# Half-size units in a one-core kernel that multiplies by one 8192x8192 matrix seven times

## What was changed

A unit becomes one tile of 128 vector rows: 512 KB, 4 KB in each partition, 8 units per block and 27 slots instead of 13. Every place in the order that named quarters of a block still stands at the same quarter; the squared use follows two small units later instead of one large one. The row sums are kept over 1024 columns, so that the addition of the two halves (`row_fold`) is gone. The layout of `adj` in HBM and the order of the vectors' tiles follow.

```diff
-NQ = 4
+NQ = NT
-SLOTS = 13
+SLOTS = 27
+def quarters(*which):
+    return [q for c in which for q in range(c * NQ // 4, (c + 1) * NQ // 4)]
...
-    block("own", 0, 0, (0,))
+    block("own", 0, 0, quarters(0))
...
+LAG = 2
 def twice(unit, k, s, u, q):
     unit("shared", k, s, u, q)
-    if q > 0:
-        unit("again", k, s, u, q - 1)
-    elif u > 0:
-        unit("again", k, s, u - 1, NQ - 1)
-    elif s > 1:
-        unit("again", k, s - 1, s - 2, NQ - 1)
+    q -= LAG
+    if q < 0:
+        q, u = q + NQ, u - 1
+    if u < 0:
+        s, u = s - 1, s - 2
+    if s > 0:
+        unit("again", k, s, u, q)
...
-        slots = sb("slots", [P, SLOTS, 2, SW])
+        slots = sb("slots", [P, SLOTS, SW])
-        row_fold = sb("row_fold", [P, SW])
...
-                sp.dma_start(slot.rearrange("p b i -> p (b i)"),
-                             adj[(row * T + col) * NQ + q]).then_inc(landed, 16)
+                sp.dma_start(slot, adj[(row * T + col) * NQ + q]).then_inc(landed, 16)
...
-                for b in range(2):
-                    cols = slice(b * BANK + q * P, b * BANK + (q + 1) * P)
-                    nc.gpsimd.tensor_tensor(slot[:, b, cols], slot[:, b, cols], ident[:, :],
-                                            ALU.add).then_inc(eye_added, 1)
+                t, c = divmod(q, 2)
+                cols = slice(c * BANK + t * P, c * BANK + (t + 1) * P)
+                nc.gpsimd.tensor_tensor(slot[:, cols], slot[:, cols], ident[:, :],
+                                        ALU.add).then_inc(eye_added, 1)
...
-                for b in range(2):
-                    for g in roles(kind, k):
-                        first = opens and b == 0 and not (g == 0 and k == 1 and s == 1)
-                        for i in range(NI):
...
+                for g in roles(kind, k):
+                    for i in range(NI):
+                        last = nc.tensor.matmul(
+                            to[i * D:(i + 1) * D, g, :], vecs[:, (k - 1 + g) % 2, col * NT + q, :],
+                            slot[:, i * BANK:(i + 1) * BANK],
...
-                nc.vector.tensor_tensor(row_sums[:, :, :], first, slot, ALU.add).then_inc(
+                nc.vector.tensor_tensor(row_sums[:, :], first, slot, ALU.add).then_inc(
...
-                nc.vector.tensor_tensor(row_fold[:, :], row_sums[:, 0], row_sums[:, 1],
-                                        ALU.add).then_inc(rows_folded, 1)
-                dve.wait_ge(rows_folded, s + 1)
-                nc.vector.transpose(folded_rows, row_fold[:, :]).then_inc(rows_squared, 1)
+                if s == T:
+                    dve.wait_ge(vec_ready, strips_before(4, 0) + 1)
+                nc.vector.transpose(folded_rows, row_sums[:, :]).then_inc(rows_squared, 1)
```

More of the change, by code:

```diff
@@ L47, in first_sweep @@
         turn(1, j)
-    block("own", 0, 0, (0,))
+    block("own", 0, 0, quarters(0))
     turn(1, 0)
-    block("own", 0, 0, (1, 2, 3))
+    block("own", 0, 0, quarters(1, 2, 3))
     for s in range(1, T):
@@ L54, in first_sweep @@
         if s == 1:
-            block("alone", 1, T - 1, (0,))
+            block("alone", 1, T - 1, quarters(0))
             post(1, 0)
-            block("alone", 1, T - 1, (1, 2, 3))
+            block("alone", 1, T - 1, quarters(1, 2, 3))
             block("shared", 1, 0)
@@ L61, in first_sweep @@
         else:
-            block("shared", s, 0, (0, 1))
+            block("shared", s, 0, quarters(0, 1))
             post(1, s - 1)
-            block("shared", s, 0, (2, 3))
+            block("shared", s, 0, quarters(2, 3))
             lefts = lefts[1:]
@@ L87, in some @@
             unit("diag", k, d, d, q)
-    some(T - 3, (0,))
+    some(T - 3, quarters(0))
     if k in TWICE:
-        unit("again", k, T - 1, T - 2, NQ - 1)
+        for q in range(NQ - LAG, NQ):
+            unit("again", k, T - 1, T - 2, q)
     post(k, T - 1)
-    some(T - 3, (1, 2, 3))
-    some(T - 2, (0, 1))
+    some(T - 3, quarters(1, 2, 3))
+    some(T - 2, quarters(0, 1))
     some(T - 1, range(NQ))
@@ L97, in between @@
         turn(2, 0)
-    some(T - 2, (2, 3))
+    some(T - 2, quarters(2, 3))
     post(k + 1, 0)
     some(T - 4, range(NQ))
+LAG = 2
 def twice(unit, k, s, u, q):
     unit("shared", k, s, u, q)
-    if q > 0:
-        unit("again", k, s, u, q - 1)
-    elif u > 0:
-        unit("again", k, s, u - 1, NQ - 1)
-    elif s > 1:
-        unit("again", k, s - 1, s - 2, NQ - 1)
+    q -= LAG
[5 more added lines that the diff above has]
+        unit("again", k, s, u, q)
 def middle_sweep(T, k, unit, post, turn, degrees):
@@ L122, in middle_sweep @@
                     unit("shared", k, s, u, q)
-                if s > 1 and u == 0 and q == 0:
+                if s > 1 and u == 0 and q == NQ // 4 - 1:
                     post(k, s - 1)
@@ L157, in last_sweeps @@
                 block("lower", n - 1, s - 1)
-    block("lower", T - 4, T - 2, (0,))
-    unit("again", 6, T - 1, T - 2, NQ - 1)
-    block("lower", T - 4, T - 2, (1,))
+    block("lower", T - 4, T - 2, quarters(0))
+    for q in range(NQ - LAG, NQ):
+        unit("again", 6, T - 1, T - 2, q)
+    block("lower", T - 4, T - 2, quarters(1))
     post(6, T - 1)
-    block("lower", T - 4, T - 2, (2, 3))
+    block("lower", T - 4, T - 2, quarters(2, 3))
     block("lower", T - 3, T - 2)
-    block("diag", T - 2, T - 2, (0, 1))
+    block("diag", T - 2, T - 2, quarters(0, 1))
     block("lower", 0, T - 1)
-    block("diag", T - 2, T - 2, (2, 3))
+    block("diag", T - 2, T - 2, quarters(2, 3))
     for r in range(1, T - 1):
@@ L314, in graph_layers @@
         unused = partial[:, 1].rearrange("p s (t d) -> p (s t) d", d=D)
[L315 to L318, removed]
+        unused_2 = vecs[:, 1]
         weights = sb("weights", [P, SWEEPS + 2, P])
@@ L344, in graph_layers @@
         rows_added = sem("rows_added")
-        rows_folded = sem("rows_folded")
         rows_squared = sem("rows_squared")
@@ L403, in _ @@
                 elif slot_no[key] == ROWS:
-                    sp.wait_ge(rows_folded, T + 1)
-                sp.dma_start(slot.rearrange("p b i -> p (b i)"),
-                             adj[(row * T + col) * NQ + q]).then_inc(landed, 16)
+                    sp.wait_ge(rows_squared, T + 1)
+                sp.dma_start(slot, adj[(row * T + col) * NQ + q]).then_inc(landed, 16)
         @block.gpsimd
@@ L455, in _ @@
                 act.wait_ge(mean_ready, n)
-                by_tile(n, ACT.Square, x_squared, lambda t: unused_2[t], bias=neg_mean, accum_out=x_dev)
+                by_tile(n, ACT.Square, x_squared, lambda t: unused_2[:, t, :], bias=neg_mean, accum_out=x_dev)
                 act.wait_ge(scale_ready, n)
@@ L558, in shared @@
                     pe.wait_ge(landed, count)
-                for b in range(2):
-                    for g in roles(kind, k):
-                        first = opens and b == 0 and not (g == 0 and k == 1 and s == 1)
-                        for i in range(NI):
[L563 to L568, removed]
+                for g in roles(kind, k):
[3 more added lines that the diff above has]
+                            slot[:, i * BANK:(i + 1) * BANK],
+                            start=opens and not (g == 0 and k == 1 and s == 1),
+                            stop=closes and not (g == 0 and k == 1), skip_group_check=True)
                 last.then_inc(unit_done, 1)
@@ L579, in single @@
                 elif key in eye_no:
-                    upto(eye_added, 2 * eye_no[key] + 2)
+                    upto(eye_added, eye_no[key] + 1)
                 elif load_of(key) == key:
                     pe.wait_ge(landed, count)
[L583 to L588, removed]
+                for i in range(NI):
+                    last = nc.tensor.matmul(
+                        bank[i * D:(i + 1) * D, :], vecs[:, (k - 1) % 2, col * NT + q, :],
+                        slot[:, i * BANK:(i + 1) * BANK], start=opens, stop=closes,
+                        skip_group_check=True)
                 last.then_inc(unit_done, 1)
@@ L819, in add_rows @@
                 after(dve, rows_added, rows_at[key] - 1)
-                first = row_sums[:, :, :]
+                first = row_sums[:, :]
                 if n == 1:
@@ L823, in add_rows @@
                     dve.wait_ge(landed, count)
-                    after(dve, rows_folded, (key[2] if key[1] == 1 else T))
-                nc.vector.tensor_tensor(row_sums[:, :, :], first, slot, ALU.add).then_inc(
+                    after(dve, rows_squared, (key[2] if key[1] == 1 else T))
+                nc.vector.tensor_tensor(row_sums[:, :], first, slot, ALU.add).then_inc(
                     rows_added, 1)
@@ L974 @@
     a["x_rows"] = np.ascontiguousarray(
-        np.asarray(x).reshape(t, 2, NQ, P, D).transpose(3, 0, 2, 1, 4)).reshape(P, n // P, D)
+        np.asarray(x).reshape(t, 2, NQ // 2, P, D).transpose(3, 0, 2, 1, 4)).reshape(P, n // P, D)
     a["adj_units"] = np.ascontiguousarray(
```

(6 more changed lines are left out.)

## The program it belongs to

```python
h = relu(layernorm(x)); x = x + L0(h)   # twice: h = tanh(concat([adj @ h, h]) @ W[k])
h = relu(layernorm(x)); x = x + L1(h)   # 1 - 0.1 h - 0.01 sum(h * (adj @ h), 1)
h = relu(layernorm(x)); x = x + L2(h)   # three times: h = ((adj * adj) @ h) @ W.T + b
h = relu(layernorm(x)); x = x + L3(h)   # a = adj + I; deg = a.sum(1); dinv = deg ** -0.5
                                        # ((dinv[:, None] * a * dinv[None, :]) @ h) @ W
```

## Where the time went without the edit

| | |
|---|---|
| median of 3 runs | 3219.59 us (3219.23 to 3219.85) |
| profiled execution | 3220.34 us, span 3218.5 us |
| TensorE busy | 3166.2 us (98%), granted clock 1.00 |
| VectorE, ScalarE busy | 988.7 us (31%), 1114.0 us (35%) |
| L563 (two-sweep units), 10752 instructions | 2325.9 us busy, 0.216 us each |
| L585 (one-sweep units), 3584 instructions | 801.2 us busy |
| L825 VectorE addition of row sums, 247 of 128x2048 | 566.1 us busy |
| L417 GpSimd identity, 64 of 128x128 | 28.1 us busy, 460 ns each |
| loads of `adj` | 1100 of 1024 KB, median 7.6 us from issue to landing |
| HBM read | 1156.35 MB, 360 GB/s over the span |

### One profiled run, no edit

How to read it: one execution, slowest core, us unless ns; L and a number is a source line. 1 busy time by engine, 2 the same in 40 slices (tenths; PEclk the granted TensorE clock), 3 DMA queues, 4 the chain that set the end, 5 groups by cost and what they waited for, 6 DMA issues and landing times.

```text
span 3218.5 us, 35429 instructions
## 1 busy us (share of the span) xinstructions
PE 3166.2 (98%) x15458; PEld 1187.0 (37%) x15458; DVE 988.7 (31%) x1525; ACT 1114.0 (35%) x888; POOL 28.3 (1%) x68
## 2 busy tenths in 40 slices
PE   6999999999999999999999999999999999999998
PEld 2333444444333333333334444444444433333332
DVE  2799899752211455211110000000000231110112
ACT  6000000000000005555586655576665443333320
POOL 0000000000000000000000000000000000000000
PEclk9999999999999999999999999999999999999999
DMA  9999999889888889988899988899888999999998
GB/s 405 421 414 421 417 414 364 327 300 365 331 329 322 295 329 397 336 328 329 305 384 348 352 329 303 316 391 352 329 330 304 367 396 400 406 405 404 404 393 365
DMA packets 160715, 1160.78 MB, mean 361 GB/s; under 512 B 17840, under 2 KB 18224, under 8 KB 19632
## 3 DMA queue, kind: packets, MB, share of 16 engines
q1 hardware_dynamic: 158544, 1153.77, 92.1%
q10 hardware_dynamic: 2016, 4.75, 0.4%
HBM read 1156.35 MB, written 2.10 MB: 360 GB/s over the span
## 4 chain that ended last, share of the span: by engine, by line
PE 91%; DMA 5%; DVE 3%; issue 0%; ACT 0%; SPq 0%; POOL 0%; DVEq 0%; POOLq 0%
PE shared_ps L563 71%; PE sum_ps L585 13%; DMA slots<-adj_units 5%; PE shared_ps L585 5%; DVE slots L825 3%; PE post_ps L661 1%; PE post_ps L657 0%; PE turn_ps L624 0%; ACT slots L509 0%; DVE scratch L737 0%; DVE resid L739 0%; SPq L405 0%; POOL slots L417 0%; DVE scratch L836 0%; DVE row_fold L833 0%
## 5 line engine op out<-in xcount | busy, mean ns | idle before, releaser
L563 PE MATMUL shared_ps<-slots,vecs 128*64 128x512 f32 x10752 | 2325.9, 592 | 2.5 <-DMA slots<-adj_units 1.8
L563 PEld LDWEIGHTS shared_ps<-slots,vecs 128*64 128x64 f32 x10752 | 846.6, 137 | 1443.5 <-issue 1437.2
L509 ACT ACTIVATE slots<-slots 128x2048 f32<-128x2048 f32 x544 | 1033.4, 1908 | 886.2 <-PE shared_ps L563 550.9
L825 DVE TENSOR_TENSOR slots<-slots 128x2048 f32<-128x2048 f32 x247 | 566.1, 2292 | 69.3 <-DMA slots<-adj_units 49.3
L585 PE MATMUL sum_ps<-slots,vecs 128*64 128x512 f32 x2080 | 459.7, 593 | 4.9 <-DMA slots<-adj_units 4.9
L585 PE MATMUL shared_ps<-slots,vecs 128*64 128x512 f32 x1504 | 341.5, 598 | 39.4 <-DMA slots<-adj_units 35.8
L803 DVE TENSOR_TENSOR sum_sb<-shared_ps,partial 128x512 f32<-128x512 f32 x35 | 24.2, 691 | 1158.6 <-PE shared_ps L563 1158.6
L585 PEld LDWEIGHTS sum_ps<-slots,vecs 128*64 128x64 f32 x2080 | 157.3, 137 | 287.5 <-issue 275.2
L795 DVE TENSOR_TENSOR partial<-sum_ps,partial 128x512 f32<-128x512 f32 x59 | 40.8, 691 | 641.9 <-PE sum_ps L585 411.8
L585 PEld LDWEIGHTS shared_ps<-slots,vecs 128*64 128x64 f32 x1504 | 114.2, 137 | 252.7 <-issue 171.3
L467 ACT ACTIVATE partial<-shared_ps 128x512 f32<-128x512 f32 x7 | 4.2, 598 | 427.7 <-PE shared_ps L563 427.7
(11 more groups left out here) (70 smaller groups left out, 442.5 us busy)
## 6 DMA issues: line engine op xcount, KB each, us to landing
slots<-adj_units SPq DMA_DIRECT2D x1100, 1024.0 KB, 7.6
out_rows<-resid ACTq DMA_DIRECT2D x8, 256.0 KB, 7.1
resid<-x_rows ACTq DMA_DIRECT2D x1, 1536.0 KB, 10.5
weights<-w_pairs ACTq DMA_DIRECT2D x1, 576.0 KB, 8.8
resid<-x_rows SPq DMA_DIRECT2D x1, 256.0 KB, 4.1
resid<-x_rows ACTq DMA_DIRECT2D x1, 256.0 KB, 4.3
bias_sb<-bias_rows ACTq DMA_DIRECT2D x1, 96.0 KB, 13.3
ident<-eye ACTq DMA_DIRECT2D x1, 64.0 KB, 12.7
```

The lines of the kernel that those rows point to most:

```text
L509: nc.scalar.activation(slot, slot, ACT.Square).then_inc(squared, 1)
L563: last = nc.tensor.matmul(to[i * D:(i + 1) * D, g, :], vecs[:, (k - 1 + g) % 2, col * NT + 2 * q + b, :], slot[:, b, i * BANK:(i + 1) * BA ...
L825: nc.vector.tensor_tensor(row_sums[:, :, :], first, slot, ALU.add).then_inc(rows_added, 1)
```

## On the chip

Change in run time: +0.16%.

The kernel with half-size units takes 3225.22 us (median of 20 runs, 3224.42 to 3225.72) against 3219.83 us before (20 runs, 3218.59 to 3221.43): a ratio of 1.0016, 95% interval 1.001 to 1.0023. It is 5.4 us slower, 0.17%. The profiled spans are 3223.6 and 3218.5 us, 5.1 us apart.

What follows compares the result with a forecast made beforehand. TensorE was taken to bound almost everywhere, transfers in the first sweep and last 60 us. Finer hand-overs -3, VectorE +2, transfers +7 and last sweeps +3 made about +9 us: 3228 us, between 3211 and 3246.

Steps and rivals of the forecast that it cites:

- +9 us: Whole kernel: the terms -3, +2, +7 and +3 summed to about this much extra time, giving 3228 us.
- rows of 4 KB lose 1 to 4% of the rate: Where DMA engines are full: assumed rate loss from shorter rows, 3 to 13 us, with no trace row pricing it.
- the assumed 320 us: First sweep: the stretch with full DMA engines over which the 1 to 4% rate loss was taken.
- 27 slots should hide most of VectorE's lag: VectorE becomes as slow as the loads, a unit going from 2.29 to 2.45 us; slots hide most, leaving 0 to 4 us.
- the +2 of the sum: VectorE's term: the part of its lag from smaller additions that slots do not hide, from a range of 0 to 4 us.
- The price of an addition: VectorE's row sums: 2292 ns over 2048 elements, 1224 ns over 1024.
- the transfers (+7): Where DMA engines are full: the term for 4 KB rows moving slower, from a range of 3 to 13 us.
- The +3 us for slower transfers in the last sweeps: Last sweeps: slower 4 KB rows allowed 0 to 6 us, since buffers cover part.
- 2 to 4 us in all: Gain from halved hand-overs, once where the first sweep stops being bound by loads and once at the end; -3 in the sum.

## Looking back

### Why the prediction was right in its time and in part wrong in its reasons

The main cause: in the first part of the first sweep TensorE waits for loads (up to 256 us before the change, 346 us after it), and the loads depend on two things: the rate of the DMA engines, and VectorE, which has to add a unit into the row sums before its slot is free. The change slowed both. One MB (2^20 bytes) of the matrix takes the DMA engines 2.56 us instead of 2.49 with rows of 4 KB (409 and 421 GB/s), and VectorE 2.66 us instead of 2.39 with twice the additions. The fifth of the eight strips of that sweep (a strip is one eighth of its result) ends 6.3 us later. With loads of 8 KB rows put back it still ended 5.2 us later, with half of VectorE's additions left out 4.0 us later, and with both 1.7 us earlier than before the change; that last kernel took 3217.57 us beside 3219.67 for the kernel before, where the change itself took 3225.22. So the two costs overlap: while one is there, taking the other away gives back 1.1 us (the rows) or 2.2 us (the additions) of the 6.3. The last kernel also has less work for VectorE than the old one and 1 MB more of slots for loads, so a small third cost is not excluded.

- The forecast was 3228 us, 3211 to 3246, with 0.45 for slower by over 0.2% and 0.35 for within 0.2%. Measured: 3225.22 us, slower by 0.17%, with an interval of 0.1 to 0.23%. Direction and range hold, and of the two likelier classes the second came, with an interval that reaches into the first. The range says little: it went from 9 us faster to 26 us slower. That +9 us came as near as this to +5.4 is partly luck, since a term that was too small (VectorE) and a sum that ignored the overlap worked against each other.
- The forecast that the transfers bind in the first sweep and that rows of 4 KB lose 1 to 4% of the rate, 3 to 13 us, held. The rate fell from 421 to 409 GB/s, 2.9%, and with only the loads split in the old kernel the first sweep lost 5.3 us. That is less than the 9.3 us that 2.9% of the assumed 320 us would be; the stretch was read too long, since the old kernel's TensorE waits for its last load of that sweep at 256 us and not at 330. The Trainium skill, page "DMA: Bandwidth & Descriptors", section "iDMA fabric — 4 AXI ports for 8 engines, asymmetric across TPBs", lists a load stream of 1 MiB loads with 4 KiB rows, issued from SyncE, at 408.7 GB/s; the old kernel with such loads agrees, at 409.
- The step that failed was that 27 slots should hide most of VectorE's lag, for 0 to 4 us. With nothing but the additions split in the old kernel, the time was 3224.72 us, 4.9 us more, and the sweep lost 4.7 us, nearly as much as by the rows. Beside the slower loads the additions cost 2.2 us, which looks like the +2 of the sum, but it is small because the two losses overlap and not because slots hid the lag. The slots put the loss off and did not take it away: in that run the first two strips ended within 0.2 us of the old times, and the third came 4.6 us late; after it TensorE is the slowest and next to nothing more is lost. The price of an addition was read well (1224 ns forecast, 1225 measured). The gap between dependent additions was named but not priced: 0.10 us, twice per MB instead of once, so that a MB costs VectorE 2.66 us where 2.45 was forecast. The Trainium skill, page "VectorE: DVE Perf Modes", section "The TRN2 errata — SBUF-src ops pay a fixed extra latency per instruction", says that such operations are slower by a cost that is fixed for each instruction. The rows fit that: a line through 1225 ns for 1024 elements and 2292 ns for 2048 leaves 158 ns for none.
- The hint was in the old profile. The chain that ended last runs over VectorE's additions for 29.7% of the stretch from 80 to 420 us, some 100 us, and in SyncE's waits 187 us of the first sweep were waits for VectorE to free a slot. An engine that is already in the chain at 2.39 us beside 2.49 has little room for 11% more. The chain of the changed kernel has no addition in it and 31.9% of loads: it names the slower transfers alone, and only the run with half of the additions shows that VectorE still costs 2.2 us there.
- The sum added the transfers (+7) and VectorE (+2). Side by side they are not a sum: the old kernel lost 5.3 us by the rows alone and 4.7 us by the additions alone, and the change, with both, 6.3 us.
- The +3 us for slower transfers in the last sweeps was not there where it was looked for: TensorE has no wait for loads from 346 us to about 3160 us. In the last 65 us, where it waits for loads again, the old kernel with split loads lost 2.1 us more (read at VectorE's additions of the outputs, it was 5.3 us behind the old kernel at the first and 7.4 at the last), while the changed kernel lost nothing (5.2 us, then 4.7). There the smaller unit pays what was forecast for it: about 2.5 us, and some 0.9 us at the end of the first strip (1.3 us late where the split loads alone were 2.2). The estimate had been 2 to 4 us in all.
- Not foreseen: 1.1 us come back between the sweeps. Twice TensorE had waited for ScalarE to square a large unit, 0.39 us on record at the first place; after the change there is no such wait. With the 0.2 us that a wait hides in the busy time, this is the 0.6 us that come back there. The lines of TensorE before and after the change at the first such place:

```profile
1213.70 3.60 PE L563 MATMUL shared_ps<-slots,vecs 128*64 128x512 f32 x16
1217.69 8.80 PE L563 MATMUL shared_ps<-slots,vecs 128*64 128x512 f32 x40 [0.39 <-ACT slots L509]
```

```profile
1219.97 12.19 PE L567 MATMUL shared_ps<-slots,vecs 128*64 128x512 f32 x56
```

  The same 56 instructions are one piece after the change; the changed kernel's lag behind the old one falls from 6.3 to 5.7 us here and to 5.2 us at the like place near 2560 us.

### What to carry to other kernels

When one engine fills slots and another has to free them, compare their times per byte, gaps included, before and after. A finer split that slows both costs less than the sum of the two alone (here 6.3 us, for 5.3 and 4.7), and what undoing one part gives back is less than that part costs alone (1.1 and 2.2 us). Undo both before calling a cause small, and do not take a cause for absent because the chain in the profile does not name it.

### What the runs showed of the hardware

- At 1 MB in one load or 512 KB in two, rows of 4 KB moved at the same 409 GB/s (3227.70 and 3227.42 us for the whole kernel): the number of loads cost nothing here, and the length of the rows 2.9%.
- Twice as many waits and signals on TensorE cost nothing that shows: from the end of the fifth strip to the end of the first sweep, where it waits for nothing, both kernels take 293.64 us, and its two-sweep matmuls (10752 instructions) were busy 2326.3 us after the change and 2325.9 us before.
- A longer kernel had the smaller sum of TensorE's waits for loads: 24.1 us after the change against 42.5 before, the 11 us of the start included before and not after. Each wait hides some 0.22 us in the busy time of the matmul behind it. The end of a strip in the timeline showed the loss that these sums hid: 6.3 us by the fifth strip.
